# Two fp32 products of a chunked recurrence as three fp32r passes, with buffers written in place

## The edit

The decayed scores are written back into PSUM (pS) in place of SBUF, and the weighted values into pC. ScalarE copies each into an fp32r high part, VectorE subtracts that to make a low part, and the same is done with keys and values once per unit. Both products then use mm3. To make room in SBUF, q32 and s32 hold one unit in place of two, with alternating layouts, so that a new head's row is written over a chunk that was read; v32 and its parts have one buffer each. The order of some work on ScalarE and VectorE moves with it.

```diff
-        q32 = sb("q32", 2 * R * UNIT)
-        s32 = sb("s32", 2 * R * UNIT)
+        q32 = sb("q32", R * UNIT)
+        s32 = sb("s32", R * UNIT)
...
-        vs = sb("vs", 512)
+        vsh = sb("vsh", 512, F32R)
+        vsl = sb("vsl", 512, F32R)
...
-        kn = [sb(f"kn{i}", UNIT) for i in range(2)]
-        v32 = [sb(f"v32{i}", UNIT) for i in range(2)]
+        knh = [sb(f"knh{i}", UNIT, F32R) for i in range(2)]
+        knl = [sb(f"knl{i}", UNIT, F32R) for i in range(2)]
+        v32 = [sb("v32", UNIT)] * 2
+        vh = [sb("vh", UNIT, F32R)] * 2
+        vl = [sb("vl", UNIT, F32R)] * 2
+        dech = sb("dech", 512, F32R)
+        decl = sb("decl", 512, F32R)
...
-            return v[:, s // CU, :, (s % CU) * C:(s % CU + 1) * C]
+            return v[:, :, s, :] if s < CU else v[:, s - CU, :, :]
+
+        def head_of(v, par, h):
+
+            return v[:, h, :, :] if par == 0 else v[:, :, h, :]
...
             def scores(t, s, u):
                 if s % CU == 0:
                     pe.wait_ge(g_k, after(u)); pe.wait_ge(g_q, after(t + CU - 1))
-                pe.wait_ge(v_sf, after(t - 1))
+                pe.wait_ge(v_dl, after(t - 1))
                 mm(heads(pS[:, :]), chunk(kT, s), chunk_of(q_v, s), True, True).then_inc(pe_s, 1)
...
             def attention(t, s, k, u):
-                pe.wait_ge(v_sf, after(t))
+                pe.wait_ge(a_dh, after(t)); pe.wait_ge(v_dl, after(t))
                 if s % CU == 0:
-                    pe.wait_ge(a_v, after(u))
+                    pe.wait_ge(a_v, after(u)); pe.wait_ge(v_vl, after(u))
                 pe.wait_ge(v_yg, after(t - 1))
-                intra = mm(pY[:, :], chunk(v32, s), dec[:, :], True, s == 0)
+                intra = mm3(pY[:, :], chunk(vh, s), chunk(vl, s), dech[:, :], decl[:, :], True, s == 0)
...
             def chunk_state(k, s, u):
                 if s % CU == 0:
-                    pe.wait_ge(a_kn, after(u))
-                pe.wait_ge(v_vs, after(k)); pe.wait_ge(v_st, after(k - 1))
-                mm(pC[:, :], chunk(kn, s), vs[:, :], True, True).then_inc(pe_cs, 1)
+                    pe.wait_ge(a_kn, after(u)); pe.wait_ge(v_knl, after(u))
+                pe.wait_ge(a_vsh, after(k)); pe.wait_ge(v_vsl, after(k)); pe.wait_ge(v_st, after(k - 1))
+                mm3(pC[:, :], chunk(knh, s), chunk(knl, s), vsh[:, :], vsl[:, :], True, True).then_inc(pe_cs, 1)
...
+            def scores_hi(t):
+                act.wait_ge(v_sf, after(t)); act.wait_ge(pe_y, after(t - 1))
+                f(dech[:, :], pS[:, :], ACT.Copy).then_inc(a_dh, 1)
...
             def values(u, usb, t, k):
                 act.wait_ge(pe_vt, after(u))
                 act.wait_ge(pe_y, after(t)); act.wait_ge(v_vs, after(k))
-                f(v32[usb][:, :], pK[:, :], ACT.Copy).then_inc(a_v, 1)
+                f(v32[usb][:, :], pK[:, :], ACT.Copy)
+                f(vh[usb][:, :], pK[:, :], ACT.Copy).then_inc(a_v, 1)
 
             def keys(u, usb, k):
                 act.wait_ge(pe_kt, after(u))
                 act.wait_ge(pe_cs, after(k))
-                f(kn[usb][:, :], pK[:, :], ACT.Copy).then_inc(a_kn, 1)
+                f(knh[usb][:, :], pK[:, :], ACT.Copy).then_inc(a_kn, 1)
+
+            def weighted_hi(k):
+                act.wait_ge(v_vs, after(k))
+                f(vsh[:, :], pC[:, :], ACT.Copy).then_inc(a_vsh, 1)
...
                     if not (first and s == 0):
                         rms(t - 1)
+                    if nxt:
+                        exp_cum(t + 1, s + 1, T)
+                    if ahead and h == 3:
+                        values_t(un)
+                    scores_hi(t)
+                    if not (first and s == 0):
+                        y_hi(t - 1)
                     if s == 1:
                         act.wait_ge(pe_o, after(T - 1))
                         for k, m in o_late:
                             w_hi(G, N, m, k)
-                    if nxt:
-                        exp_cum(t + 1, s + 1, T)
-                    if ahead and h == 3:
-                        values_t(un)
-                    if not (first and s == 0):
-                        y_hi(t - 1)
                     if ahead and h == 2:
                         keys(un, usb, K - 1 if s < CU else K + CU - 1)
+                    if s < KEPT:
+                        weighted_hi(K + s)
...
-                        values(un, usb, t - CU, K + s - CU)
+                        values(un, usb, t, K + min(s, KEPT - 1))
...
                     c = slice(h * C, (h + 1) * C)
-                    last = stt(out=dec[:, c], in0=pS[:, c], scalar=scal_v[:, DT, s, h:h + 1], in1=dec[:, c],
+                    last = stt(out=pS[:, c], in0=pS[:, c], scalar=scal_v[:, DT, s, h:h + 1], in1=dec[:, c],
                                op0=ALU.mult, op1=ALU.mult)
                 last.then_inc(v_sf, 1)
 
+            def scores_lo(t):
+                dve.wait_ge(a_dh, after(t))
+                minus(decl[:, :], pS[:, :], dech[:, :]).then_inc(v_dl, 1)
+
+            def values_lo(u, usb):
+                dve.wait_ge(a_v, after(u))
+                minus(vl[usb][:, :], pK[:, :], vh[usb][:, :]).then_inc(v_vl, 1)
+
             def weighted_values(k, s, u):
-                dve.wait_ge(pe_cs, after(k - 1))
+                dve.wait_ge(pe_cs, after(k - 1)); dve.wait_ge(v_st, after(k - 1))
                 if s % CU == 0:
                     dve.wait_ge(a_v, after(u))
-                tt(heads(vs[:, :]), chunk(v32, s).unsqueeze(1).to_broadcast([P, R, D]),
+                tt(heads(pC[:, :]), chunk(v32, s).unsqueeze(1).to_broadcast([P, R, D]),
                    ahead_v[:, W, s, :].unsqueeze(2).to_broadcast([P, R, D]), ALU.mult).then_inc(v_vs, 1)
+
+            def weighted_lo(k):
+                dve.wait_ge(a_vsh, after(k))
+                minus(vsl[:, :], pC[:, :], vsh[:, :]).then_inc(v_vsl, 1)
+
+            def keys_lo(u, usb):
+                dve.wait_ge(a_kn, after(u))
+                minus(knl[usb][:, :], pK[:, :], knh[usb][:, :]).then_inc(v_knl, 1)
...
                     decayed_scores(t, s)
+                    if s % CU == 0:
+                        values_lo(U + s // CU, 0)
                     if not (first and s == 0):
                         gated(t - 1)
+                    scores_lo(t)
+                    if s < KEPT:
+                        weighted_values(K + s, s, U + s // CU)
                     if s == 1:
                         for k, m in o_late:
                             w_lo(N + m, SLOT[m], k)
-                    if s < KEPT:
-                        weighted_values(K + s, s, U + s // CU)
                     if look:
                         rope(t + CU, usb)
+                    if look and h == 2:
+                        keys_lo(U + s // CU + 1, usb)
+                    if s < KEPT:
+                        weighted_lo(K + s)
...
-                pool.wait_ge(pe_y, after(c - 1))
+                pool.wait_ge(v_sf, after(c - 1))
...
-            def q_sum(p, par, h):
+            def q_sum(p, par, h, free=None):
                 pool.wait_ge(v_rope, after(p))
-                tt(q_v[:, par, h, :], tq[:, :], tr[:, :], ALU.add).then_inc(g_q, 1)
+                if free is not None:
+                    pool.wait_ge(g_qe, after(free))
+                tt(head_of(q_v, par, h), chunks(tq[:, :]), chunks(tr[:, :]), ALU.add).then_inc(g_q, 1)
...
-            def silu(p, par, h):
+            def silu(p, par, h, free=None):
                 pool.wait_ge(a_sg, after(p))
-                tt(s_v[:, par, h, :], gcb[:, :], sg[:, :], ALU.mult).then_inc(g_silu, 1)
+                if free is not None:
+                    pool.wait_ge(g_t, after(free))
+                tt(head_of(s_v, par, h), chunks(gcb[:, :]), chunks(sg[:, :]), ALU.mult).then_inc(g_silu, 1)
```

More of the change, by code:

```diff
@@ L152, in build @@
         xl_v = xl[:, :].rearrange("p (k t) -> p k t", k=KT)
-        q_v = q32[:, :].rearrange("p (u h t) -> p u h t", u=2, h=R)
-        s_v = s32[:, :].rearrange("p (u h t) -> p u h t", u=2, h=R)
+        q_v = q32[:, :].rearrange("p (a b t) -> p a b t", a=R, b=CU)
+        s_v = s32[:, :].rearrange("p (a b t) -> p a b t", a=R, b=CU)
         def slab(w, k):
@@ L159, in chunk_of, with chunks @@
         def chunk_of(v, s):
-            return v[:, s // CU, :, (s % CU) * C:(s % CU + 1) * C]
+            return v[:, :, s, :] if s < CU else v[:, s - CU, :, :]
+        def head_of(v, par, h):
+            return v[:, h, :, :] if par == 0 else v[:, :, h, :]
+        def chunks(t):
+            return t.rearrange("p (c t) -> p c t", c=CU)
         def chunk(t, s):
@@ L185, in build @@
         biasB = st32[:, :]
[L186 to L192, removed]
+        ashwin = fg[1][:, 0:KT * 2 * RANK].rearrange("p (k r) -> p k r", k=KT)
+        gateP = [fg[1][:, 256 + i * 16:272 + i * 16].rearrange("p (t b) -> p t b", t=NT) for i in range(BATCH)]
+        delta = fg[1][:, 288:320]
+        dtbB = fg[1][:, 320:352]
+        expA = fg[1][:, 352:384]
```

(20 more changed lines are left out.)

## What the kernel has to compute

```python
scores = jnp.einsum('bhnid,bhnjd->bhnij', qc, kc)
decay = jnp.where(causal, jnp.exp(G[..., :, None] - G[..., None, :]), 0.0)
y_intra = jnp.einsum('bhnij,bhnjd->bhnid', scores * decay, xc)
k_dec = kc * jnp.exp(Glast - G)[..., None]
cstates = jnp.einsum('bhnjd,bhnje->bhnde', k_dec, xc)
...
y_inter = jnp.einsum('bhnid,bhnde->bhnie', qc * jnp.exp(G)[..., None], prev)
y = (y_intra + y_inter).reshape(B, H, L, D).transpose(0, 2, 1, 3)
...
y = y / rms * gnorm_w
y = y * (gate * jax.nn.sigmoid(gate))
return y.reshape(B, L, H * D) @ Wo.T
```

## The kernel as it stood

| what | before |
|---|---|
| median of 3 runs | 1906.57 us (1904.7 to 1907.3) |
| profiled execution, its own time | 1907.01 us |
| its span | 1905.2 us |
| PE busy | 1854.3 us (97%) |
| DVE busy | 1256.4 us (66%) |
| ACT busy | 1086.4 us (57%) |
| POOL busy | 1035.9 us (54%) |
| longest waits of PE, whole run | 8.6 us (pY for DVE, 4 times), 8.0 us (first DMA), 7.1 us (start) |

### Profiler output for the unedited kernel

One profiled execution on the slowest core, in us unless ns is written; L12 is line 12 of the kernel. 1 busy time (PEld: TensorE's weight loads), 2 busy tenths in 40 slices (PEclk: granted clock), 3 DMA queues, 4 the chain that ended last, 5 costly groups with the idle time before them and its releaser, 6 DMA issues. The chain is left out here.

```text
span 1905.2 us, 27497 instructions
## 1 busy us (share of the span) xinstructions
PE 1854.3 (97%) x8024; PEld 1406.9 (74%) x8024; DVE 1256.4 (66%) x2425; ACT 1086.4 (57%) x2124; POOL 1035.9 (54%) x858
## 2 busy tenths in 40 slices
PE   5989999999999999999999999999999999999996
PEld 4767777777777777777777777777777777777774
DVE  5576667676666666667677767666666666766663
ACT  4555566555555655565556555655565556555653
POOL 3345555555555555555566655555555555555564
PEclk9999999999999999999999999999999999999998
DMA  7322111111111111020343211111111102111112
GB/s 228 116 89 73 51 55 54 52 56 38 65 51 57 59 44 61 28 83 35 131 144 110 59 53 56 40 64 52 56 59 44 61 28 83 33 66 50 56 61 83
DMA packets 69594, 127.66 MB, mean 67 GB/s; under 512 B 7505, under 2 KB 8097, under 8 KB 69537
## 3 DMA queue, kind: packets, MB, share of 16 engines
q1 hardware_dynamic: 68880, 125.33, 20.3%
q0 software_dynamic: 656, 1.64, 0.3%
HBM read 114.10 MB, written 12.85 MB: 67 GB/s over the span
## 5 line engine op out<-in xcount | busy, mean ns | idle before, releaser
L469 PE MATMUL pO<-wh,yq 128*128 128x512 f32 (+1 forms) x1032 | 348.6, 398 | 5.9 <-POOL yq L1378 5.6
L1373 POOL TENSOR_TENSOR yw<-yw,s 128x512 f32<-128x512 f32 x128 | 165.7, 1294 | 276.5 <-ACT yw L767 276.5
L1378 POOL TENSOR_TENSOR yq<-yw,yq 128x512 fp32r<-128x512 f32 x128 | 183.4, 1433 | 199.4 <-ACT yq L767 199.4
L469 PE MATMUL pQ<-xh,wh 128*128 128x512 f32 x512 | 250.4, 489 | 0.0
L1046 DVE SCALAR_TENSOR_TENSOR dec<-pS,scal,dec 128x128 f32<-128x128 f32 x512 | 143.9, 343 | 159.5 <-PE pS L469 126.2
L767 ACT ACTIVATE yq<-yw 128x512 fp32r<-128x512 f32 x128 | 81.0, 633 | 286.4 <-DVE yw L1095 286.4
L767 ACT ACTIVATE pZ<-pY 128x512 f32<-128x512 f32 x128 | 74.5, 582 | 296.9 <-PE pY L469 296.9
L469 PEld LDWEIGHTS pO<-wh,yq 128*128 128x128 f32 (+1 forms) x1032 | 195.6, 190 | 52.4 <-issue 6.5
L469 PE MATMUL pG<-xh,wh 128*128 128x512 f32 x512 | 218.5, 427 | 0.0
L1353 POOL TENSOR_SCALAR_AFFINE_SELECT dec<-gb 128x512 f32<-128x512 f32 x128 | 84.2, 658 | 241.2 <-issue 131.0
L469 PE MATMUL pO<-wl,yq 128*128 128x512 f32 x512 | 203.4, 397 | 0.0
(11 more groups left out here) (185 smaller groups left out, 4102.8 us busy)
## 6 DMA issues: line engine op xcount, KB each, us to landing
raw<-wstream SPq DMA_DIRECT2D x224, 256.0 KB, 4.0
gb<-decay_rows SPq DMA_DIRECT2D x128, 256.0 KB, 3.5
acc<-x SPq DMA_DIRECT2D x16, 256.0 KB, 8.3
fg<-gate_layer SPq DMA_DIRECT2D x16, 256.0 KB, 2.9
fx<-x SPq DMA_DIRECT2D x16, 256.0 KB, 3.3
out<-fg SPq DMA_DIRECT2D x16, 256.0 KB, 2.1
x_hi<-xh SPq DMA_DIRECT2D x2, 1024.0 KB, 4.9
x_lo<-xl SPq DMA_DIRECT2D x2, 1024.0 KB, 7.4
```

What stands on the lines that cost most here:

```text
L469: return nc.tensor.matmul(o, l, r, start=start, stop=stop)
L1373: tt(heads(yw[:, :]), heads(yw[:, :]), chunk_of(s_v, s), ALU.mult).then_inc(g_t, 1)
L1378: tt(yl[:, :], yw[:, :], yh[:, :].bitcast(F32), ALU.subtract).then_inc(g_yl, 1)
```

## On the chip

Slower: a run takes 0.71% more time than it did.

The kernel after takes 1919.5 us (1918.27 to 1926.45, 6 runs); the kernel before took 1906.93 us in the 6 runs beside it. The ratio is 1.0071, with a 95% interval of 1.0054 to 1.0087: the change made the kernel slower. The profiled spans differ by the same 12.5 us (1917.7 against 1905.2 us).

A forecast was written before the change was run, and what follows sets the result against it. TensorE was taken to bound the kernel, so a step shortens by what leaves its queue: 1906.6 us less 38 us for the changed products plus 1 us for stalls gives 1869 us, range 1863 to 1884.

The forecast's parts named there:

- TensorE sets the end and its clock is full: From 700 to 800 us TensorE was taken as busy for all 100 us at granted clock 1.00, bounding the kernel.
- 240 products give back 0.16 us each, 38 us: 128 products with the decayed scores and 112 chunk states, each shorter in three fp32r passes than in fp32, on TensorE.
- The added subtractions take 0.69 us each and the one for the decayed scores is ready in time: On VectorE, 0.69 us each; the scores' one done near 789.8 or 790.5, before its product starts at 791.53.
- Stalls cost 1 us: TensorE waits added in steps with three weight slabs to split, where little VectorE idle time is left: 1 us in all.
- The way to end slower: VectorE's queue, 1.6 us longer per step, delivers the squares' low part 0.7 us late every step: about 1958 us; slower 0.05.

## Review

### Why the prediction was wrong

It gave 1869 us, with a chance of 0.92 on faster; the kernel took 1919.5 us against 1906.9 us before, 0.7% slower. A step is counted here from the start of its scores to the start of the next, and the eight steps of a group are numbered from 0. In steps 2 and 4 VectorE makes the low parts of three newly loaded weight pieces (slabs), and behind them in its queue the low part of the squares, which TensorE needs for their sum.

- **TensorE sets the end and its clock is full.** Right: in the middle of the run TensorE was busy for 100 us of 100 before the change, at a granted clock of 1.00 then and after it.
- **240 products give back 0.16 us each, 38 us.** Right, a little small. A product went from 0.85 or 0.86 us to 0.68 us, and a step with both from 12.22 to 11.86 us, 0.18 us for each: 43 us.
- **The added subtractions take 0.69 us each and the one for the decayed scores is ready in time.** Right inside the loop: it takes 0.69 us and the product waits for it only at the change of batches, three times and for 1.0 us at most, besides once for 2.7 us in the first step and four times in the last group.
- **Stalls cost 1 us.** This is the step that failed; they cost about 54 us. The prediction took VectorE's slack from a step with two slabs (1.36 us idle before the squares' subtraction) and priced the steps with three at next to nothing, without their queue. In the kernel before VectorE had 0.76 us of idle time at that place in step 2 and none in step 4, and the squares' low part was ready 2.1 and 2.0 us before TensorE summed the squares. With the change VectorE comes to the slabs 3.0 us later in step 2 and 1.5 us later in step 4, so that it splits them while GpSimd makes its query sum and decayed queries. A slab subtraction has both operands in SBUF, and beside these it takes 1.0 to 1.2 us on average in place of the 0.63 us (1.89 us for three) that it takes alone. The squares' low part is ready 3.2 and 2.7 us later than before, and TensorE waits. The trace of the kernel before had the sign: three slabs took 2.36 us in step 4, not 1.9, with GpSimd's query sum beside the last.
- **The way to end slower was a late low part of the squares.** It named the right wait, from the added work alone and in every step, at 1958 us; it came in two steps of eight, with the overlap as its larger part, at 1919.5 us. It was held unlikely because VectorE is idle for nearly a third of the time, which is a mean over the steps and says little of the queue ahead of the squares in the two fullest ones.

The main cause of the slower time is the overlap of VectorE's slab subtractions with GpSimd's query sum and decayed queries, ahead of a subtraction that TensorE waits for. With GpSimd's query sum held back until the slabs are split, and nothing else changed, three slabs took 1.89 us in place of 3.58, and the kernel took 1881.2 us, 1.3% faster than before. With only the squares' low part moved ahead of the slabs it took 1880.0 us. The earlier mask on GpSimd is no part of the cause: with its old wait, in one run, the kernel took 1932.4 us. VectorE's longer queue is the condition, and a smaller cause by itself: with the overlap gone step 2 still takes 15.58 us in place of 15.12. With the chunk state back in fp32, 1.2 us less work in step 2 and 0.6 in step 4, TensorE's wait for the squares fell from 39.2 to 22.0 us, but half the saving went too, and the time stayed at 1920.2 us.

The sum in steps: stalls apart, the steps of a group are shorter by 2.62 us in all, 42 us over 16 groups. Without a stall step 2 is 15.12 us (with the squares' low part ahead of the slabs) and step 4 14.62 us (with GpSimd's query sum held back); with it they are 16.69 and 15.79 us, so 2.74 us are lost in each of 15 groups (the last group splits no new slabs), 41 us. Of these 34 us went when the query sum was held back, and 7 us, all in step 2, are the longer queue's own. Steps at the change of batches are 9 us in all over their medians. The start, the first step and the last group cost 5 us more, and the end behind the last scores is 0.8 us shorter. 41 + 9 + 4 - 42 is 12, and the spans differ by 12.5 us. At the change of batches VectorE also multiplies the finished output with the gate layer. VectorE there in the kernel after:

```profile
990.25 3.64 DVE L1060 TENSOR_TENSOR wl<-raw,wh 128x512 fp32r<-128x512 f32 x3
993.81 0.68 DVE L1159 TENSOR_TENSOR fg<-acc,fg 128x512 f32<-128x512 f32 x1
994.41 0.68 DVE L1060 TENSOR_TENSOR sq<-pZ,sq 128x512 fp32r<-128x512 f32 x1
```

and TensorE:

```profile
987.11 0.47 PE L482 MATMUL pY<-dech,vh 128*128 128x512 f32 x1 [0.63 <-DVE decl L1060]
995.24 0.71 PE L482 MATMUL pZ<-sq,ones_r 128*128 128x512 f32 x2 [2.11 <-DVE sq L1060]
```

With one more product (fg) in the queue ahead of the squares the wait is 2.11 us there, where it is 0.90 us in step 4 of other groups. That product costs most beside slow slabs: with GpSimd's query sum held back it was still there, this step took 14.67 us in place of 17.88, and the change of batches cost 4 us in place of 9. The 4 us of the start, the first step and the last group are read from the trace; no run took them away.

### What to carry to other kernels

When work moves off the bounding engine onto one that is 66% busy, look at the fullest step and not at the mean: list what stands in that engine's queue ahead of the result that the bounding engine wants, and what the neighbour does at the new time. A VectorE operation with both operands in SBUF that comes to run beside GpSimd's is best costed at the overlapped duration, which the old trace often shows already in its longest instances. Before giving up such a change, try the order: one wait on an engine with time to spare, or one urgent instruction ahead of the bulk, turned 0.7% slower into 1.3% faster here.

### What the hardware showed that was not expected

- Both sides pay for the overlap. GpSimd's decayed queries take 1.74 us beside the slabs and 1.29 us alone, and three slabs take 3.58 us (4.08 when GpSimd works beside nearly all of them) in place of 1.89.
- A multiplication with both inputs in SBUF can still keep its time beside GpSimd: that of the weighted values, now written to PSUM, took 690 ns in the median and 896 at most, while GpSimd's subtraction for the output, which starts 0.1 to 0.2 us after it in steps 2 and 4, took 1.7 us in the median and 1.26 us at least. The Trainium skill, "SBUF — State Buffer", section "Who interferes with whom", says that the order of issue, and not the shape of the operation, decides which of the two is blocked. These times agree with it.
- Three fp32r passes cost 0.68 us where one fp32 product cost 0.85 to 0.86, with two records for the fp32 one.
